# The batch loop of a fused attention and expert kernel as straight code

## The edit

The loop over batches becomes a loop of the program that writes the code: its body stands three times in the instructions of every engine. The batch number is then a plain integer, and everything that was computed from the register (counts of waits, addresses) is a constant. Two places that took an integer batch for batch 0 now index by `b * NT + t`.

```diff
-        def attention(eng, before, step):
+        def attention(before, step):
             before()
             for s in range(STEPS):
                 step(0, 0, s, False)
-            with eng.Fori(0, B - 1) as b:
+            for b in range(B - 1):
                 for u in range(1, UNITS + 1):
                     for s in range(STEPS):
                         step(b + u // UNITS, u % UNITS, s, False)
...
-                row = xacc[:, t, :] if isinstance(b, int) else xacc[:, bass.ds(b * NT + t, 1), :].rearrange("p a d -> p (a d)")
+                row = xacc[:, b * NT + t, :] if isinstance(b, int) else xacc[:, bass.ds(b * NT + t, 1), :].rearrange("p a d -> p (a d)")
...
-            attention(sp, before, step)
+            attention(before, step)
```

More of the change, by code:

```diff
@@ L718, in step @@
                     piece_low(s - PIECE)
-            attention(pool, before, step)
+            attention(before, step)
             for job in range(1, JOBS):
@@ L893, in step @@
                     slots_round(0)
-            attention(act, before, step)
+            attention(before, step)
             def gelu(n):
@@ L1331, in slots_low @@
                                 ALU.subtract).then_inc(s_ready, 1)
-            attention(dve, before, step)
+            attention(before, step)
             def x_low(hf):
@@ L1686, in step @@
                     slots_turn(0)
-            attention(pe, before, step)
+            attention(before, step)
             values(B - 1, UNITS - 1, STEPS - 1)
```

## The program it belongs to

```python
lat = layer_norm(latents);  ctx = layer_norm(context)          # 4 x 512 x 256, 4 x 1024 x 256
q = lat @ Wq;  k, v = split(ctx @ Wkv);  k = apply_rope(k, cos, sin)
attn = softmax(clip(einsum('bhnd,bhsd->bhns', q, k) * 64 ** -0.5, -11, 11))
x = x + tanh(g_xattn) * (einsum('bhns,bhsd->bhnd', attn, v) @ Wo + bo)
# experts: E = 4, two of them per row, hidden width 1024
h = gelu(x_norm @ w1[e] + b1[e]);  y = h @ w2[e] + b2[e]
x = x + tanh(g_ffn) * sum_over_chosen(gate * (y - c_sel) + ...)
```

## Where the time went without the edit

| what | before |
|---|---|
| time, median of 3 runs | 1189.33 us (1188.56 to 1189.46) |
| the profiled execution's own time | 1185.64 us |
| its span | 1183.9 us |
| TensorE matmul busy (PE) | 1115.0 us, 94% |
| VectorE busy (DVE) | 1020.2 us, 86% |
| ScalarE busy (ACT) | 650.1 us, 55% |
| GpSimd busy (POOL) | 639.7 us, 54% |
| PE busy in 75 to 350 us, 350 to 600 us, 600 to 850 us | 270.0, 243.9, 241.0 us |
| DVE busy in the same stretches | 255.4, 232.1, 222.1 us |
| instruction queues q8 and q14 | 1.15 MB and 0.41 MB |
| instructions in the span | 22867 |

### Its profile

How to read it: one execution, slowest core, us unless ns; L and a number is a source line. 1 busy time by engine, 2 the same in 40 slices (tenths; PEclk the granted TensorE clock), 3 DMA queues, 4 the chain that set the end, 5 groups by cost and what they waited for, 6 DMA issues and landing times.

```text
span 1183.9 us, 22867 instructions
## 1 busy us (share of the span) xinstructions
PE 1115.0 (94%) x8087; PEld 750.4 (63%) x8087; DVE 1020.2 (86%) x1751; ACT 650.1 (55%) x1223; POOL 639.7 (54%) x593
## 2 busy tenths in 40 slices
PE   4899999999999999999999999998769999999997
PEld 3555555655655565455555656664439999999886
DVE  6699999899899989989999998878777887875797
ACT  4554556655556665455576554544356767764421
POOL 5334566344356534535654454217838877887750
PEclk9999999999999999999999999998989999999999
DMA  6100100000010000000000004001354655756212
GB/s 173 37 10 11 37 24 15 10 10 11 18 30 24 14 10 10 12 24 23 24 14 10 10 10 152 10 10 37 118 193 143 233 187 187 242 191 225 72 37 71
DMA packets 67128, 79.33 MB, mean 67 GB/s; under 512 B 10936, under 2 KB 60480, under 8 KB 67008
## 3 DMA queue, kind: packets, MB, share of 16 engines
q1 hardware_dynamic: 64688, 71.47, 18.8%
q0 software_dynamic: 2304, 6.29, 1.6%
q10 hardware_dynamic: 16, 0.00, 0.0%
HBM read 64.65 MB, written 13.11 MB: 66 GB/s over the span
## 4 chain that ended last, share of the span: by engine, by line
PE 71%; DVE 13%; POOL 6%; issue 5%; ACT 2%; DMA 2%; SPq 1%; POOLq 0%; DVEq 0%; ACTq 0%
PE pv L1543 14%; PE sc L1529 13%; PE kv L1474 5%; PE kv L1476 5%; PE kv L1475 5%; PE sc L1474 4%; PE sc L1476 4%; PE sc L1475 4%; PE tr L1515 3%; PE mi L1474 3%; PE mi L1475 3%; PE mi L1476 3%; DVE acc L1020 3%; POOL slots_x L642 2%; PE mi L1553 2%
## 5 line engine op out<-in xcount | busy, mean ns | idle before, releaser
L801 ACT ACTIVATE prob<-sc 128x1024 f32<-128x1024 f32 x256 | 249.4, 1029 | 216.9 <-PE sc L1529 210.4
L613 POOL TENSOR_TENSOR rot_s<-k_raw,sinb 128x256 f32<-128x256 f32 x128 | 109.3, 854 | 371.1 <-ACT k_raw L749 370.9
L1543 PE MATMUL pv<-prob,val 128*32 128x512 f32 x2048 | 245.7, 597 | 2.7 <-DVE recip L1039 1.5
L1529 PE MATMUL sc<-q_hid,big 64*128 64x512 f32 x1536 | 213.9, 410 | 14.6 <-ACT prob L801 10.1
L1005 DVE TENSOR_SCALAR prob<-prob 128x1024 f32<-128x1024 f32 x256 | 183.0, 728 | 45.3 <-ACT prob L801 41.9
L1529 PEld LDWEIGHTS sc<-q_hid,big 64*128 64x128 f32 x1536 | 135.2, 185 | 119.5 <-issue 73.0
L1020 DVE TENSOR_TENSOR acc<-acc,prob 128x1024 f32<-128x1024 f32 x128 | 196.0, 1553 | 0.0
L617 POOL TENSOR_TENSOR rot_c<-rot_c,rot_s 128x256 f32<-128x256 f32 x128 | 141.2, 1103 | 35.6 <-DVE rot_c L994 20.0
L1543 PEld LDWEIGHTS pv<-prob,val 128*32 128x32 f32 x2048 | 56.6, 109 | 112.0 <-issue 89.6
L1474 PE MATMUL kv<-big,acts 128*128 128x512 f32 x256 | 114.5, 447 | 7.1 <-DVE rot_c L994 5.8
L662 POOL TENSOR_TENSOR big<-val,big 128x512 fp32r<-128x512 f32 x72 | 93.1, 1301 | 28.6 <-ACT big L828 24.0
(11 more groups left out here) (250 smaller groups left out, 2506.2 us busy)
## 6 DMA issues: line engine op xcount, KB each, us to landing
val<-in_L_ffn_w SPq DMA_DIRECT2D x18, 1024.0 KB, 5.5
prob<-in_L_ffn_w SPq DMA_DIRECT2D x18, 1024.0 KB, 7.4
rows<-in_ctx SPq DMA_DIRECT2D x32, 128.0 KB, 2.1
w_raw<-in_L_xattn_Wq SPq DMA_DIRECT2D x16, 256.0 KB, 2.6
w_raw<-in_L_xattn_Wo SPq DMA_DIRECT2D x64, 64.0 KB, 1.9
slots_x<-c_aff SPq DMA_DIRECT2D x1, 3840.0 KB, 12.8
rows<-slots_x SPq DMA_DIRECT2D x15, 256.0 KB, 8.1
slots_y<-acc SPq DMA_DIRECT2D x15, 256.0 KB, 2.1
```

The lines of the kernel that those rows point to most:

```text
L613: g.tensor_tensor(rot_s[:].rearrange("p (h a c) -> p h a c", h=4, a=2), kh[:, :, ::-1, :], sinb[:, t].unsqueeze(1).to_broadcast([P, 4, 2, ...
L801: a.activation(prob[:, s % 2, i, :], sc[i][:], ACT.Exp, scale=DH ** -0.5).then_inc(exp_done[i], 1)
L1529: last = mm(sc[i][:, h * N:(h + 1) * N], kst[rows_h, u % 2, j, lk, t * P:(t + 1) * P], q_sp[rows_h, p % 2, lq, :], start=lk + lq == 0, sto ...
L1543: last = mm(pv[g * 32:(g + 1) * 32, :], val[:, u % 2, 2 * c + i, at:at + 32], prob[:, s % 2, i, h * N:(h + 1) * N], start=c == 0 and i == ...
```

## Expected

The prediction took TensorE to bound the attention: 1189.3 us less 4.5 us for its two loop turns gives 1184.8 us, taken as 1185.0 us with some tenths back through VectorE; range 1183.0 to 1187.2 us.

## Measured

Run time stayed within half a per cent, down by 0.44%.

| | before | straight code |
|---|---|---|
| time, median of 6 runs | 1189.1 us (1188.56 to 1189.46) | 1184.61 us (1181.76 to 1186.04) |
| the profiled execution: time, span | 1185.64, 1183.9 us | 1181.76, 1180.0 us |
| PE, DVE, ACT, POOL busy | 1115.0, 1020.2, 650.1, 639.7 us | 1118.4, 1015.7, 649.8, 609.8 us |
| instruction queues q8, q14 | 1.15, 0.41 MB | 1.08, 0.33 MB |

The ratio is 0.9956, with a 95% interval of 0.9945 to 0.9967: 4.5 us by the medians, 3.9 to 6.5 us by the interval.

A forecast was written before the change was run, and what follows sets the result against it.

The forecast's parts named there:

- TensorE bounds the attention, so only its gaps count: Attention, 75 to 600 us: TensorE busy for 514 of 525 us, so a change counts by TensorE gaps opened or closed.
- The two turns leave 2.12 and 2.40 us idle, and straight code closes both: TensorE at the starts of the loop's second and third pass: both idle gaps should close, a gain of 4.5 us.
- Register counts and addresses cost nothing that shows: Second step of a unit making keys, values and queries: 6.56 us in the loop, 6.58 us in straight code behind it.
- VectorE may take some tenths back, through waits like those for the rotated keys: VectorE, 93% busy in these stretches, used TensorE's gaps to catch up; losing them may return some tenths of a us.
- Straight code fetches no more than the loop did: Instruction queues: 1.56 MB for 22,867 instructions, about 68 bytes each, so the loop's body was probably fetched again each pass.
- The rival of the prediction: Tripled code: body had stayed on chip, now some four fetch stalls of 2.3 us, 1194 us; slower by over 0.2%: 0.06.
- The sum, 1185.0 us: Whole kernel: 1189.3 - 4.5 = 1184.8 us, taken as 1185.0 us with some tenths back through VectorE.

## Review

### Why the prediction was right in the main cause, and what it mis-sized

The main cause is TensorE's own two turns of the loop. With straight code on TensorE alone and the loop kept on the other four engines the kernel took 1184.73 us, as with straight code everywhere (1184.61 us); with the loop on TensorE alone it took 1189.34 us, against 1190.2 us for the loop everywhere on the same chip. Each set of runs had its own runs of the kernel before, so ratios compare best: 0.9965 for straight code on TensorE alone, 0.9956 for straight code everywhere, 1.000 for the loop on TensorE alone.

- *TensorE bounds the attention, so only its gaps count.* Right within the noise. Straight code on the four others, with TensorE still looping, measured a ratio of 1.000 (0.9986 to 1.0015), although GpSimd's busy time fell from 639.7 to 611.6 us in its traced execution. The interval leaves the four at most 1.7 us of gain.
- *The two turns leave 2.12 and 2.40 us idle, and straight code closes both.* Right. The steps that end with a turn fell from 7.39 and 7.67 us to 5.21 us each, and no idle time of TensorE is marked "issue" between 100 and 800 us any more.
- *Register counts and addresses cost nothing that shows.* Right for the step that was compared: it took 6.56 us in the loop and takes 6.58 us in the straight code. A small cost does show elsewhere. The last two steps of unit 2 took 12.06 and 12.05 us together in the first two passes where TensorE looped (12.07 and 12.06 us with the loop on TensorE alone), and 11.94 to 11.96 us in the three kernels with straight code on TensorE. That is 0.1 us for each pass; what part of the loop costs it wasn't taken apart.
- *VectorE may take some tenths back, through waits like those for the rotated keys.* This is the step that failed, in its size and in its place. The steps right behind the turns grew from 6.07 and 6.06 us to 6.81 us, so 0.74 + 0.75 = 1.49 us of 4.64 came back, a third, where the sum had allowed 0.2 us. The wait is for the sums that the denominators need, not for the keys. Toward the end of unit 0 VectorE has extra statistics to make for rows of the batch before, and is late; TensorE's idle turn hid that. With those statistics moved one unit later in two batches, the two steps took 6.07 us again and the steps behind the new place rose to 6.81 and 6.82 us. The turn is not the whole of it, as VectorE's timeline below shows.
- *Straight code fetches no more than the loop did.* Right: the instruction queues moved 1.08 + 0.33 MB instead of 1.15 + 0.41 MB. The rival of the prediction, fresh stalls of some 2.3 us in the tripled code, shows nowhere in TensorE's waits between 100 and 800 us.
- *The sum, 1185.0 us.* Measured: 1184.61 us. The gain at the two turns, by the traces, is 4.64 - 1.49 = 3.15 us, less than the 4.5 us by the medians, and below the 3.9 to 6.5 us of that comparison's interval; it lies within the 2.5 to 5.8 us of the kernel with straight code on TensorE alone (0.21% to 0.49% of 1190.2 us). From 1189.1 us it would give 1185.95 us, so a return that was larger than forecast and a rest of 1.3 us that nobody forecast cancel. That the forecast came so close is thus partly luck.

Where the rest comes from is open. Some of it may be the form of the other four engines. The last step of unit 2 and the first of unit 3 in the third pass (steps 87 and 88, counted from 0 over all batches) took 13.12 and 13.06 us together where those engines looped and 12.21 us twice where they were straight code (12.77 us with the statistics moved); in the first pass the fifth step of unit 2 (step 20) went the other way, 6.49 us twice against 6.76 to 6.84 us. From the start of the loop, step 8, to step 104 the traces of before and after differ by 621.77 - 618.10 = 3.67 us. Behind that single traces say little: the waits of steps 117 and 125, in the last batch, differ by up to 2.9 us between the five traces, in no order of the kernels; and the stretch from step 126 to the end took 321.3 us before, 324.4 after, 324.0 with straight code on TensorE alone, 322.9 with the loop on TensorE alone and 323.7 with the statistics moved. The traced execution of before, 1185.64 us, lies 3.5 us below its median of 1189.1 us. With one trace for each kernel, a rest of some 1 us can't be assigned.

VectorE's timeline shows the missed step. After the change, around the first pass's end:

```profile
293.24 1.21 DVE L1005 TENSOR_SCALAR prob<-prob 128x1024 f32<-128x1024 f32 x1
...
295.04 3.89 DVE L1020 TENSOR_TENSOR acc<-acc,prob 128x1024 f32<-128x1024 f32 x2
```

Before the change, with the turn in the stretch:

```profile
292.74 0.66 DVE L1005 TENSOR_SCALAR prob<-prob 128x1024 f32<-128x1024 f32 x1
...
293.99 2.88 DVE L1020 TENSOR_TENSOR acc<-acc,prob 128x1024 f32<-128x1024 f32 x2
...
296.79 1.27 DVE L1207 COPY f_stats<-f_stats 128x8 f32 x1
```

After the change the second of the two sums ends at 298.93 us, and TensorE's second half of the denominators starts at 298.98 us. Before, it ended at 296.87 us, 2.64 us ahead of the denominators at 299.51 us. So without the turn of 2.18 us some 0.46 us would have been left by these figures, and there was more to it. After the change the sums also began 0.58 us later in TensorE's step (5.80 us behind its first scores instead of 5.22), as the clamp ahead of them took 1.21 us instead of 0.66; and they took 3.89 us instead of 2.88, as they met GpSimd's work in another order (see the last section).

With the loop on TensorE alone the sums took as long as in straight code, but with the turn they still ended at 299.61 us, 1.08 us ahead of the denominators at 300.69 us:

```profile
295.74 3.87 DVE L1029 TENSOR_TENSOR acc<-acc,prob 128x1024 f32<-128x1024 f32 x2
```

What the predicted wait for the rotated keys costs stands in the trace of before, at the loop's end. There is no turn there, and the old order of VectorE and GpSimd held:

```profile
705.18 1.66 PE L1529 MATMUL sc<-q_hid,big 64*128 64x512 f32 x12
707.06 0.44 PE L1515 MATMUL tr<-ident,rot_c 128*128 128x128 f32 x2 [0.22 <-POOL rot_c L617]
```

That step took 6.36 us, 0.29 us more than 6.07. In the other four traces it waits for the sums instead and takes 6.81 or 6.82 us. Why the order changed stays open.

### What to carry to other kernels

Look for the turns of a register loop in the timeline of the engine that bounds the stretch: an "issue" gap ahead of the body's first instruction, times the number of turns, is what straight code can win there. Here it was enough to write out that engine alone. Then take off what the gap did for others: an engine that is some 90% busy may have caught up in it, so look at what the steps right behind the turn wait for, and at how far ahead of its reader the other engine's last work ended. A place of the same work without a turn, such as the loop's end, shows what may come back, though here it came back larger (0.74 us against 0.29 us) because two other engines met in another order. Here moving such work merely moved the wait, as the new place had no more slack than the old one.

### What the runs showed of the hardware

A taken jump back in TensorE's program left it idle for 2.08 to 2.40 us, four times out of four in two kernels, while the loop's entry and its exit showed no gap (the steps ahead of them took 5.20 or 5.21 us). The instruction queue q8 moved 70 packets with TensorE looping and 66 with straight code on it, whatever the other engines did: packets of 1.15 MB / 70 = 16.4 KB, two more for each turn. The section "Instruction fetch mechanics" of the Trainium skill's page "Runtime: NRT & Kernel Launch" says that instructions are streamed in blocks of 16 KiB, and that a taken branch to a target outside of what is held has to fetch that block first. The packet size agrees and the extra packets at the turns fit it; how the 2.1 us divide between the fetch and the jump wasn't taken apart.

How long VectorE and GpSimd took beside each other went with which of them began first. After the change VectorE's pair of sums (295.04 us) began 0.18 us behind a GpSimd add, and a GpSimd subtraction began within the pair. The add took 0.73 us and the pair 3.89:

```profile
294.86 0.73 POOL L617 TENSOR_TENSOR rot_c<-rot_c,rot_s 128x256 f32<-128x256 f32 x1 [0.96 <-DVE rot_c L994]
295.56 2.28 POOL L607 TENSOR_TENSOR wo<-w_raw,wo 128x512 fp32r<-128x512 f32 x1
```

Before the change the sums (293.99 us) had begun 0.16 us ahead of the add. The add took 1.63 us and the pair 2.88:

```profile
294.15 1.63 POOL L617 TENSOR_TENSOR rot_c<-rot_c,rot_s 128x256 f32<-128x256 f32 x1
295.74 2.28 POOL L607 TENSOR_TENSOR wo<-w_raw,wo 128x512 fp32r<-128x512 f32 x1
```

The page "SBUF — State Buffer" of the Trainium skill says, in its section "SBUF: two separate sides", that a GpSimd operation that reads SBUF and a VectorE operation with two inputs from SBUF lock one pair of ports, and that the one that starts first holds it for its whole instruction. The times fit that: the second sum ended 1.09 us behind the end of the subtraction after the change (298.93 against 297.84 us), and 1.09 us behind the end of the add before it (296.87 against 295.78 us). None of the runs here took one of the two operations away.
